# Causal attention with two heads in the row halves of TensorE, and the first group's maxima beside the projections

### What is the reference?

```
x = x + attention(layernorm(x))         # x: 4 x 2048 x 256; 16 heads of 16, causal softmax, biases
x = x + experts(layernorm(x))           # 8 gated experts (256 -> 256 -> 256), weights from a sigmoid router

scores = einsum("bhqd,bhkd->bhqk", q, k) / sqrt(16);  scores = where(causal, scores, lowest)
out = einsum("bhqk,bhkd->bhqd", softmax(scores), v) @ wo + bo
```

### What does the change do?

- A head's stack has 48 rows (high, high, low against high, low, high) and two rows for the maximum, 50 in all; heads of a pair stand at rows 0 and 64 of the same tile, and a matmul takes the rows of one half. The maxima are no longer negated; the two rows of k hold -1.
- The work of the maxima is put into cells of one bank. Two adjacent cells of heads in different halves may be one operation: their matmuls alternate, and one reduction reads both banks. The causal mask of the diagonal is added by two matmuls of 64 rows and 256 columns per cell.
- The split of the maxima into two parts goes from VectorE to GpSimd, the copy of the turned maxima to ScalarE.
- The maxima of the first group's first tiles are worked out within the last ten tiles of `project`, which holds fewer PSUM banks (2 for q and k, 1 for the transposes; 4 and 2 before). There ScalarE writes the high parts straight from PSUM; VectorE no longer casts them.
- The last tile's stores of `project` are sent in `attend`; the first tile of `feed` is divided by its sums at the end of `attend`; the loops of TensorE in `attend` and `feed` are written out; the layer norm loses one step; small steps of `feed`'s first tile are moved.

```diff
-KMAX = P - 2
-KSCORE = P
+HALF = P // 2
+PAIRS_G = G // 2
+KMAX = 3 * HD
+KSCORE = KMAX + 2
+Q_STACK, K_STACK = (0, 0, 1), (0, 1, 0)
...
+def max_ops(cells, first):
+    ops, y = [], 0
+    while y < len(cells):
+        two = (first + y) % BANKS == 0 and y + 1 < len(cells) and cells[y][0] != "rows"
+        two = two and cells[y][:4] == cells[y + 1][:4] and len(cells[y][4]) == len(cells[y + 1][4])
+        two = two and cells[y][4][0][0] % 2 != cells[y + 1][4][0][0] % 2
+        ops.append((y, y + 1) if two else (y,))
+        y += len(ops[-1])
+    return ops
...
+    def split(self, pool, n, j, passed_pool, very_first=False):
...
+        pool.tensor_copy(high, maxima).then_inc(self.max_high, 1)
+        pool.wait_ge(self.max_high, nth)
+        pool.tensor_tensor(low_part, maxima, high.bitcast(F32), ALU.subtract).then_inc(self.max_split, 1)
+        pool.tensor_copy(self.max_s[:, j, 0], self.max_h[:].bitcast(F32)).then_inc(self.max_split, 1)
...
+    def reduce(self, dve, cell, kind, j, c, segments, bank, many):
...
+        banks = self.ps_m[:, bank:bank + many]
+        if kind == "chunk":
+            out, values = self.part[:, j, r:r + many, c], banks
...
+        dve.tensor_reduce(out, values, AX_X, ALU.max).then_inc(self.reduced, 1)
...
+    def products(self, pe, k, cells, banks):
+        for nth in range(len(cells[0][4])):
+            for cell, bank in zip(cells, banks):
...
+                query, key, stack = (j * BLOCKS + i) * P, (c * BLOCKS + block_n) * P, slice(h % 2 * HALF, h % 2 * HALF + KMAX)
...
+                ins = pe.matmul(self.ps_m[:, bank, first:first + many * P], self.q_st[k][stack, h // 2, query:query + P],
+                                self.k_st[k][stack, h // 2, key:key + many * P],
+                                start=kind != "diag" or nth == 0, stop=kind != "diag")
...
 # project
             def tile(t, k, after):
...
-                            ins = pe.matmul(ps_qk[m][:], w_s[wh][:, m // 2, c, (m % 2) * P:(m % 2 + 1) * P],
+                            ins = pe.matmul(ps_qk[m % 2][:], w_s[wh][:, m // 2, c, (m % 2) * P:(m % 2 + 1) * P],
...
-                    if m == 1 and after:
-                        transpose(t + 1, 1 - k)
+                    if m < KT and after:
+                        transpose(t + 1, 1 - k, m)
+                    first_maxima(t, m)
...
 # attend
-                for h in (2 * half, 2 * half + 1):
-                    ins = pe.matmul(ps_s[half][:, h % 2, first:], k_st[k][:, h, kb * P:(kb + 1) * P],
-                                    q_st[k][:, h, j * TILE + first:(j + 1) * TILE], start=True, stop=True)
+                for a in range(2):
+                    stack = slice(a * HALF, a * HALF + KSCORE)
+                    ins = pe.matmul(ps_s[half][:, a, first:], k_st[k][stack, half, kb * P:(kb + 1) * P],
+                                    q_st[k][stack, half, j * TILE + first:(j + 1) * TILE], start=True, stop=True)
...
             def group(n, k, pair, after=True):
-
-                if k == 0:
-                    pe.wait_ge(pool_made, ALL_MADE)
                 for u in range(NU):
-                    for piece in range(3):
-                        if piece == 2:
-                            times_v(n, k, pair, u)
-                        elif u + AHEAD < NU:
+                    for piece in range(PIECES):
+                        for o in PLAN[PIECES * u + piece]:
+                            op(n, k, pair, o, after)
+                        if piece < 2 and u + AHEAD < NU:
                             scores(n, k, u + AHEAD, piece)
-                        elif after:
+                        elif piece < 2 and after:
                             scores(n + 1, 1 - k, u + AHEAD - NU, piece)
...
+                    times_v(n, k, pair, u)
...
-            with pe.Fori(0, GROUPS // 2 - 1) as it:
-                for k in range(2):
-                    group(it * 2 + k, k, it)
-            group(GROUPS - 2, 0, GROUPS // 2 - 1)
-            group(GROUPS - 1, 1, GROUPS // 2 - 1, after=False)
+            for n in range(GROUPS):
+                group(n, n % 2, n // 2, after=n < GROUPS - 1)
```

More of the change, by code:

```diff
@@ L82, in ln_variance, with ln_root @@
     chain.wait(dve, tile)
-    dve.tensor_scalar(small[:, 0, :], moments[:, :, 1], EPS, None, ALU.add).then_inc(var_ready, 1)
-def ln_root(dve, chain, tile, small, var_ready, std_ready):
+    dve.tensor_scalar(small[:, 0, :], moments[:, :, 1], EPS, 0.25, ALU.add, ALU.mult).then_inc(var_ready, 1)
+def ln_root(dve, chain, tile, small, var_ready, std_ready, between=None):
     var, std, rec, tmp = (small[:, n, :] for n in range(4))
@@ L97, in ln_root @@
     chain.wait(dve, tile)
-    chain.up(dve.tensor_scalar(tmp, std, 0.5, None, ALU.mult))
-    chain.wait(dve, tile)
-    chain.up(dve.reciprocal(rec, tmp))
+    chain.up(dve.reciprocal(rec, std))
     chain.wait(dve, tile)
@@ new lines, with tile_cells @@
+PAIRS_G = G // 2
+KMAX = 3 * HD
+KSCORE = KMAX + 2
+Q_STACK, K_STACK = (0, 0, 1), (0, 1, 0)
+LATER = 4
+EXTRA = 24
+PIECES = 3
+BANKS = 3
+ORDER = (0, 2, 1, 3)
+SLOTS = TILES_B + 2
+SLOT = {"two": 3, "three": 3, "ends": 4, "diag": 5}
+def tile_cells(j):
+    cells = [("diag", j, j, [(h, i, i, 1) for i in ORDER]) for h in range(G)]
+    for a in range(2):
+        two = [(h, 2, 0, 2) for h in (a, a + 2)]
+        cells += [("two", j, j, [x]) for x in two] if (j, a) == (0, 1) else [("two", j, j, two)]
+    cells += [("three", j, j, [(h, 3, 0, 2) for h in (a, a + 2)]) for a in range(2)]
+    cells += [("ends", j, j, [(a, 1, 0, 1), (a + 2, 1, 0, 1), (a, 3, 2, 1), (a + 2, 3, 2, 1)]) for a in range(2)]
+    for c in reversed(range(j)):
+        cells += [("chunk", j, c, [(h, i, 0, BLOCKS)]) for i in ORDER for h in range(G)]
+    return cells
@@ new lines, in with_rows, with periods @@
+def with_rows(cells, j, rows):
+    return cells[:LATER] + [("rows", j, j, [])] + cells[LATER:] if rows else cells
+def periods():
+    tile = {j: tile_cells(j) for j in range(TILES_B)}
+    last = TILES_B - 1
+    second = with_rows(tile[last - 1], last, True)
+    at = LATER + 1 + EXTRA
+    period = [(0, x) for x in second[at:]]
+    for j in reversed(range(last - 1)):
+        period += [(0, x) for x in with_rows(tile[j], j + 1, True)]
+    third = [(1, x) for x in tile[last]]
+    period += third[:LATER] + [(0, ("rows", 0, 0, []))] + third[LATER:] + [(1, x) for x in second[:at]]
+    return [(x[0], 0, *x[1:]) for x in tile[last] + second[:at]], [(x[0], later, *x[1:]) for later, x in period]
@@ new lines, in last_of_tiles @@
+def last_of_tiles(cells, ops):
+    tile = [cells[x[-1]][1:3] if cells[x[0]][0] != "rows" else None for x in ops]
+    ended = {}
+    for o, x in enumerate(tile):
+        after = [t for t in tile[o + 1:] if t is not None]
+        if x is not None and after and after[0] != x:
+            ended[o] = x
+    return ended
+BEFORE_OPS, OPS = max_ops(BEFORE, 0), max_ops(CELLS, NB)
+BEFORE_ENDED, ENDED = last_of_tiles(BEFORE, BEFORE_OPS), last_of_tiles(CELLS, OPS)
+assert list(BEFORE_ENDED.values()) == [(0, TILES_B - 1)]
@@ new lines @@
+assert sorted(ENDED.values()) == sorted([(0, j) for j in range(TILES_B - 1)] + [(1, TILES_B - 1)])
+ROWS = {x[2]: y for y, x in enumerate(CELLS) if x[0] == "rows"}
+BEFORE_ROWS = next(y for y, x in enumerate(BEFORE) if x[0] == "rows")
+BEFORE_REDUCED = [sum(BEFORE[x[0]][0] != "rows" for x in BEFORE_OPS[:o + 1]) for o, cells in enumerate(BEFORE_OPS) for _ in cells]
+REDUCED = [sum(CELLS[x[0]][0] != "rows" for x in OPS[:o + 1]) for o, cells in enumerate(OPS) for _ in cells]
+NB_REDUCED, REDUCTIONS = BEFORE_REDUCED[-1], REDUCED[-1]
@@ new lines, with op_plan, vector_time @@
+assert [REDUCED[y - BANKS] - REDUCTIONS for y in range(BANKS)] == [BEFORE_REDUCED[y - BANKS] - NB_REDUCED for y in range(BANKS)]
+OWN = max(y for y, x in enumerate(CELLS) if x[0] != "rows" and x[1] == 0)
+RECIPROCALS = len(OPS) * 3 // 4
+def op_plan():
+    def vector_time(o):
+        return 0 if CELLS[OPS[o][0]][0] == "rows" else len(OPS[o]) * TILE + 150
+    wide = [(TILE - first) / TILE for _, _, first in UNITS]
+    ahead = [wide[(u + AHEAD) % NU] for u in range(NU)]
+    units = [max(2.05 * ahead[u], 1.1 * wide[u] + 0.6 * ahead[u]) + 0.4 for u in range(NU)]
+    whole, plan, at, o, spent = sum(vector_time(o) for o in range(len(OPS))), [], 0, 0, 0
+    for u, w in enumerate(units):
+        at += w
+        ops = []
+        while o < len(OPS) and (spent + vector_time(o) / 2 <= whole * at / sum(units) or u == NU - 1):
+            ops.append(o)
+            spent += vector_time(o)
+            o += 1
+        plan += [ops[:1], ops[1:-1], ops[1:][-1:]]
+    return plan
@@ L156, in project @@
         hi_ready = sem("hi_ready")
[L157 to L161, removed]
+        lo_ready, v_ready, stored, STORES = most.lo_ready, most.v_ready, most.stored, most.STORES
         block = ctx.enter_context(nc.Block())
@@ L176, in _ @@
                     "(j p) d -> p j d", p=P)).then_inc(x_landed[k], 16)
```

(192 more changed lines are left out.)

497 lines of the change are left out of this document (279 added, 218 removed).

### Where does the old version spend its time?

The page is one execution under the profiler, slowest core; times in us unless marked ns, Lnnn a source line. Parts: engine busy times, 40 slices in busy tenths (PEclk is TensorE's granted clock), DMA queues, the critical chain, the costliest instruction groups (busy, mean ns, idle before and its releaser), DMA issues. The chain is left out here.

```text
span 3529.3 us, 60870 instructions
## 1 busy us (share of the span) xinstructions
PE 3294.7 (93%) x19008; PEld 2223.8 (63%) x19008; DVE 2595.7 (74%) x5407; ACT 1502.1 (43%) x1911; POOL 507.1 (14%) x485
## 2 busy tenths in 40 slices
PE   6868999999999999999999999869999999999999
PEld 5644554554555555555555555458888888888888
DVE  7866776776777767777777777277777777777776
ACT  2312555555555555555555565622322222222221
POOL 5660100000010100000001000142111111111110
PEclk9976999999999999999999999989999999999999
DMA  5895322313322331331232231120000010010100
GB/s 188 290 242 78 52 45 49 61 30 56 55 42 43 54 66 33 55 55 35 51 55 44 47 50 40 36 72 25 25 31 26 28 40 25 25 31 25 38 12 13
DMA packets 190208, 200.26 MB, mean 57 GB/s; under 512 B 27952, under 2 KB 127664, under 8 KB 189872
## 3 DMA queue, kind: packets, MB, share of 16 engines
q1 hardware_dynamic: 189872, 196.06, 25.2%
HBM read 126.76 MB, written 69.21 MB: 56 GB/s over the span
## 5 line engine op out<-in xcount | busy, mean ns | idle before, releaser
L729 DVE TENSOR_REDUCE at_part<-at_psm 128x1 f32<-128x512 f32 (+2 forms) x1936 | 1242.5, 682 | 416.9 <-PE at_psm L784 295.3
L673 ACT ACTIVATE at_probs<-at_pss 128x1024 f32<-128x1024 f32 (+3 forms) x1280 | 1100.8, 896 | 915.5 <-PE at_pss L766 912.4
L784 PE MATMUL at_psm<-at_k,at_q 126*128 126x512 f32 (+3 forms) x2560 | 956.5, 421 | 35.2 <-DMA at_k<-k_lo 25.9
L766 PE MATMUL at_pss<-at_q,at_k 128*128 128x512 f32 (+3 forms) x2560 | 768.4, 386 | 74.4 <-DMA at_q<-m_all 50.9
L784 PEld LDWEIGHTS at_psm<-at_k,at_q 126*128 126x128 f32 x2560 | 486.2, 197 | 538.4 <-DVE at_part L729 385.6
L804 PE MATMUL at_pso<-at_probs,at_v 128*32 128x512 f32 (+3 forms) x5120 | 608.0, 547 | 0.1
L766 PEld LDWEIGHTS at_pss<-at_q,at_k 128*128 128x128 f32 x2560 | 459.7, 195 | 177.7 <-issue 67.8
L1031 ACT ACTIVATE fe_silu<-fe_psg 128x512 f32<-128x512 f32 x256 | 153.1, 598 | 896.2 <-PE fe_psu L1254 895.9
L664 POOL TENSOR_SCALAR_AFFINE_SELECT at_probs<-at_probs 128x512 f32<-128x512 f32 x256 | 163.2, 637 | 1857.7 <-ACT at_probs L673 1857.7
L1254 PE MATMUL fe_psg<-fe_x2s,fe_w_ex 128*128 128x512 f32 x1536 | 406.3, 399 | 20.9 <-DVE fe_h_f L1141 11.5
L1254 PE MATMUL fe_psu<-fe_x2s,fe_w_ex 128*128 128x512 f32 x1536 | 402.3, 396 | 0.0
(11 more groups left out here) (118 smaller groups left out, 1782.0 us busy)
## 6 DMA issues: line engine op xcount, KB each, us to landing
v_all<-pr_v SPq DMA_DIRECT2D x64, 256.0 KB, 4.2
at_q<-q_hi SPq DMA_DIRECT2D x128, 128.0 KB, 3.8
at_q<-q_lo SPq DMA_DIRECT2D x128, 128.0 KB, 4.9
at_k<-k_hi SPq DMA_DIRECT2D x128, 128.0 KB, 5.8
at_k<-k_lo SPq DMA_DIRECT2D x128, 128.0 KB, 6.2
at_v<-v_all SPq DMA_DIRECT2D x64, 256.0 KB, 3.9
pr_x<-in_L_attn_x_dram SPq DMA_DIRECT2D x16, 512.0 KB, 4.3
q_hi<-pr_qk_h SPq DMA_DIRECT2D x16, 512.0 KB, 2.8
```

The costliest lines, as they stand in the source:

```text
L673: act.activation(probs[u % RING][:, 2 * half:2 * half + 2, first:], ps_s[half][:, :, first:], ACT.Exp, scale=HD ** -0.5).then_inc(exp_read ...
L729: dve.tensor_reduce(part[:, j, h:h + len(segments), i, c], ps_m[y % BANKS][:, first:first + len(segments) * width].rearrange("p (a n) -> p ...
L766: ins = pe.matmul(ps_s[half][:, h % 2, first:], k_st[k][:, h, kb * P:(kb + 1) * P], q_st[k][:, h, j * TILE + first:(j + 1) * TILE], start= ...
L784: ins = pe.matmul(ps_m[y % BANKS][:, first:first + width], q_st[k][0:KMAX, h, query:query + P], k_st[k][0:KMAX, h, c * TILE:c * TILE + wid ...
```

### What were the times without the change?

| what | value |
|---|---|
| median of three runs | 3519.52 us |
| span of the profiled execution | 3529.3 us (no separate time of this execution is listed) |
| TensorE busy | 3294.7 us, 93% |
| VectorE busy | 2595.7 us, 74% |
| ScalarE busy | 1502.1 us, 43% |
| GpSimd busy | 507.1 us, 14% |
| DRAM traffic | 126.76 MB read, 69.21 MB written |

### What was expected?

TensorE was taken to bound attention at 125 us per group, then VectorE with waits at 97 us. Sum: 3519.5 - 448 (attention) - 27 (earlier scores) + 15 (slower projections) = 3060 us, range 2960 to 3220 in 8 cases of 10.

### What happened to the run time?

The kernel now needs 11.0% less time.

The changed kernel takes 3138.03 us (median of four runs, 3108.5 to 3151.59), the kernel before 3518.91 us in the same comparison: a ratio of 0.8905 (95% interval 0.8859 to 0.8952), 10.9% faster. The forecast was 3060 us, with a range of 2960 to 3220.

The account below looks back on a forecast made before the run.

Parts of the forecast that it names:

- the forecast mechanism: Attention: two heads stacked in TensorE's row halves run at once, so 2 us of score and maxima products become about 1 us.
- attention: Attention stage: a group falls from 125 us to 97 us, 28 us less, giving 448 us over 16 groups.
- the start: Before the first scores: moving the first group's maxima beside the projections gains about 27 us; the projections may pay 15 us.
- The new bound: Attention: the end of the cycle passes to VectorE and ScalarE; 84 to 88 us of VectorE work plus waits, 97 us per group.
- joined reductions: VectorE in attention: reducing two banks at once and dropping split segments removes about 50 fixed parts per group, 7 us.
- small steps moved to other engines: VectorE in attention: small steps moving to GpSimd and ScalarE take about 3 us off each group.
- the 145 ns counted for each reduction saved: VectorE's maxima: fixed part of each reduction, from 686 ns for 512 columns and 280 ns for 128.
- the waits: Attention: 10 us per group added to VectorE's work because TensorE still serves both engines in order.
- The rest: Other parts of the change, such as loops written out and the first tile divided early: taken as about zero.
- The way to the other side: Attention: halves don't run at once and TensorE's clock falls to 0.84, about 3770 us; chance of slower 0.05.

### Why was the prediction right?

The forecast was 3060 us; 3138 us came, within the range, in the forecast direction and by the forecast mechanism. That it came so near is in part luck, because two sizes were off in opposite ways: attention was to give 448 us and gave 328, and the start was to give 12 us net and gave 61.

**The main cause.** It is the two row halves of TensorE that work at once. Before the change TensorE was busy 95% of the attention stage's middle, each score and maximum matmul filling the array alone. With two heads in the two halves, the time from the first to the last score matmul fell from 1965.1 to 1637.1 us. When every score and maxima matmul of the changed kernel was widened over both halves, so that none of them could run beside another, with all other work left, it went back to 1910.6 us and the total to 3420 us (one run), at full clock. So 273 of the 328 us go with the two halves at work at once, matmuls and their weight loads together; the other 55 us are the rest of the change in this stage and were not split further. The Trainium skill ("TensorE: Matmul & The Clock Gate", section "Part 3: Packing small matmuls — row/col tiling") says that matmuls in different row groups run concurrently, and gives 3.07 times for four row tiles. The traces agree that they do: two full score matmuls take 0.40 us in the two halves and 0.64 us when each spans both, by modelled ends.

**The new bound.** The forecast said that the group, 125 us before, would then be set by VectorE: 84 to 88 us of work and 10 us of waits, 97 us together. A group takes 102 us. VectorE's work came out right, 85.6 us per group, but the steps to it don't hold: 93 us before, less 7 us for joined reductions and 3 us for small steps moved to other engines, is 83, below the 84 to 88 stated, and the 145 ns counted for each reduction saved, taken from the durations of single ones, is too much for instructions in a row. With one reduction per bank, 480 more instructions made VectorE busy 30 us longer, 62 ns for each. The mis-sized term of the sum was the waits, 16.3 us instead of 10. The forecast's 28 us per group became 20.5 us over the whole stage (328.0 / 16): about 5 us are the slower group, and the rest is that 125 us was the middle of the stage, while the mean over its 16 groups was 122.8 us.

TensorE was also taken as freer than it is. The forecast halved the 2 us of score and maxima products in a cycle of 3.07 us, which is about 41 us of a 125 us group. TensorE's busy time fell from 119 us per group (952.34 / 8) to 95 us (735.01 / 7.75), by 24 us. So "VectorE sets it" is only partly right: with half the columns reduced, VectorE had 24 us less to do per group, the group fell by only 6 us, and TensorE was busy 96.5% of the time. With half the columns of each exponential a group stayed at 102 us, so ScalarE doesn't set it. How the remaining waits between VectorE and TensorE come about isn't settled by these runs.

**The start.** The forecast took 27 us from the start for moving the first maxima and gave 15 us back to slower projections. In fact the first scores start 61.3 us earlier. The forecast counted only what stood from 284 us on. The trace of before has more: the maxima began at 247.2 us, after 26 us of waiting for the first keys, and ran until the scores at 312.1 us, the stretch from 275 to 315 us at a granted clock of 0.50. All of that is gone from between the projections and the scores; the last V projection matmul of the first stage starts at 247.2 us instead of 221.0 us, so about 26 us are paid there, not 15. This is read from the two traces; no run takes the moved maxima alone.

**The rest.** It was forecast at zero. The end of attention gained 9.9 us. The feed stage lost 11.6 us: the reciprocal of the last group's sums was moved behind the first tile's fourth slice, the loads of the second tile wait for it, and TensorE stood 19.26 us at that tile's output projection. With the reciprocal put back that wait was gone and the feed stage 18.6 us shorter (1208.5 us), which is 7 us shorter than before the change.

**The way to the other side.** It was that the halves don't run at once and the clock falls from 0.98 to the projections' 0.84, about 3770 us. Its price was too low: a clock that is 14% lower makes the time 17% longer (0.98 / 0.84), which by the same sum is about 3825 us. Neither came true. The halves do run at once. The clock was 0.59 in the first 50 us of the stage, dipped to 0.80 to 0.83 in three later stretches of 50 us, and was 0.96 over the stage. The run-to-run spread of 43 us goes along with the granted clock (0.983 in the run of 3108.5 us, 0.966 in that of 3151.59 us).

### What carries over to other kernels?

Where TensorE is busy with matmuls of short contraction that fill the array one at a time, stack two of them in its row halves, and price the gain by the work of the engine that comes next and by what is left on TensorE, not by half of TensorE's time. Allow for waits when three engines share one program order: here they were 16 us on 86 us of work. Price joined instructions by the distance between the starts of two in a row, not by their durations. When small steps are moved behind other work, look for the load that waits for them in the next tile, not only at the engine that runs them.

### What did the runs show of the hardware that was not expected?

With all score and maxima matmuls, of 48 and 50 rows, in one half of the array, the granted clock stood at 0.50 (1.2 GHz) from 260 to 3590 us, with TensorE busy all the time (one run). The changed kernel, where the same matmuls are spread over both halves, also began its attention stage low, at 0.59 from 250 to 300 us, but was at 1.00 from 300 to 350 us and at 0.96 from 260 to 1880 us. Matmuls of 112 and 114 rows had 1.00 from 260 to 2160 us. What made the difference isn't shown. The stage from the first to the last score matmul took 3340 us at the low clock with one half, 1910.6 us at full clock with each matmul over both halves, and 1637.1 us with two halves at once.

Two reductions in a row over one PSUM bank each take 0.68 us apiece but start 0.60 us apart, so joining two of them into one saved 62 ns and not the 144 ns that their durations suggest.
